# Two graph layers on one core: 24 closings of the first layer at other slots, the second layer's jobs one per slot in fours, and the first maximum over partitions taken on TensorE

### What is the reference?

```python
# layer 0: both adjacency arguments are adj
h = maximum(layernorm(x), 0)
x1 = einsum('bnf,nw->bwf', h, adj)
x2 = 2 * einsum('bnf,nw->bwf', x1, adj) - h
x = x + relu(stack([h, x1, x2, x1, x2]) @ Theta1 + bias)
# layer 1
h = einsum('bnf,fo->bno', maximum(layernorm(x), 0), w)
e = leaky_relu((h @ a_src)[:, :, None] + (h @ a_dst)[:, None, :], 0.2)
alpha = softmax(where(adj > 0, e, -inf))
x = x + einsum('bij,bjo->bio', alpha, h)
```

### What does the change do?

Closings 8 to 31, which had run four by four where their result tiles are done (slots 72 to 115), run one per slot in slots 106 to 129. The second layer's jobs come at the slot of their closing: in fours, one per slot, then four slots without, where they had come every second slot. To keep pace with this, several steps of the first attention batch stand some slots earlier: its maximum over the partitions goes through a transpose, a reduction and a matmul on TensorE and VectorE instead of GpSimd, its factors come at slot 213, its first three weight tiles at slots 218, 220 and 222, and the fourth at 224. ScalarE stages and copies (`stage_g`, `copy_ht`) ahead of its other steps of a slot. At the start the load of Theta moves behind a second load of `x`. The diff:

```diff
@@ -76,6 +76,7 @@
 MASKS = {0: 0, 1: 1, 4: 2, 10: 3}
 MASK_BLOCK = ((0, 0), (0, 1), (1, 1), (1, 0))
 APART = 10
+CLOSE_LATE = 98
 HOMES = (dict(Z11=2, Z21=1, Z12=5, Z22=4, R12=0, R11=3, R22=2, R21=1),
          dict(Z11=3, Z21=1, Z12=0, Z22=2, R12=5, R11=4, R22=3, R21=1))
 ADDS = (0, 1, 1, 2, 1, 2, 1)
@@ -109,6 +110,8 @@
 def closing_slot(i):
 
     group, m = divmod(i, TILES)
+    if TILES <= i < JOBS:
+        return CLOSE_LATE + i
     return done_slot(7 * (group // 4) + CLOSING[group % 4], m) + m % MT
 
 
@@ -119,7 +122,7 @@
 
 def c_slot(v):
 
-    return closing_slot(JOBS + v) + v % MT
+    return closing_slot(JOBS + v)
 
 
 def parts_slot(n, k):
@@ -218,6 +221,9 @@
         span = sb("span", [P, 2])
         rq = sb("rq", [P, 2, 2, NT])
         rden = sb("rden", [P, NT])
+        ones = sb("ones", [2, P])
+        top = sb("top", [2, 1])
+        top_diag = sb("top_diag", [2, 2])
         ps = ctx.enter_context(nc.psum_tensor("ps", [P, 8, 512], F32))
         PS_T, PS_Z2, PS_Z1, PS_Z0 = 4, 5, 6, 7
         PS_TC, PS_G = 5, (6, 7)
@@ -289,6 +295,9 @@
         x1_in = [sem(f"x1_in{e}") for e in range(2)]
         own_max = sem("own_max")
         all_max = sem("all_max")
+        own_turned = sem("own_turned")
+        top_ready = sem("top_ready")
+        top_spread = sem("top_spread")
         passed = sem("passed")
         guard = sem("guard")
         r_done = sem("r_done")
@@ -475,7 +484,7 @@
 
             for j in range(4):
                 load_x(j)
-                if j == 0:
+                if j == 1:
                     sp.dma_start(th[:, :, :], theta.rearrange("(m f) o -> f m o", f=D)).then_inc(theta_in, DMA)
                     sp.dma_start(bias_b[:, :], bias.partition_broadcast(P)).then_inc(theta_in, DMA)
             for c in range(Q):
@@ -505,11 +514,11 @@
                 for t in range(NT):
                     if c == (202, 208, 217, 225)[t // NW] + t % NW:
                         load_mt(t)
-                if c == 215:
+                if c == 211:
                     for e in range(2):
                         sp.wait_ge(g_out[e], NT // 2 * DMA)
                     sp.dma_start(g[0], g_v[0, 0]).then_inc(g_in[0], DMA)
-                if c == 218:
+                if c == 214:
                     sp.wait_ge(ds_out, DMA)
                     sp.dma_start(s_b[0], s_v[0, 0].partition_broadcast(P)).then_inc(s_in[0], DMA)
                 if c == 230:
@@ -638,11 +647,9 @@
                     pool.wait_ge(pad_ready, 1)
                     for e in range(2):
                         pool.dma_start(pad_dram[e], pad).then_inc(stored[e], DMA)
-                if s == 210:
+                if s == 206:
                     store_ds(0)
-                if s == 212:
-                    reduce_max(0, 0)
-                if s == 230:
+                if s == 228:
                     reduce_max(1, 1)
             store_ds(1)
 
@@ -772,7 +779,7 @@
             nc.scalar.activation(eps_root[:, :], eps_t[:, :], ACT.Sqrt)
 
             for s in range(-7, LAST + NT):
-                if 0 <= s + 3 < LAST:
+                if 0 <= s < LAST - 3:
                     high(s + 3)
                 for n in (0, 7):
                     for m in range(TILES):
@@ -788,33 +795,35 @@
                 for k in range(TILES):
                     if parts_slot(0, k) == s:
                         high_part(0, k)
+                for v in range(JOBS):
+                    if c_slot(v) == s - 7:
+                        stage_g(v)
+                for v in range(JOBS):
+                    if c_slot(v) == s - 6:
+                        copy_ht(JOBS + v, c_bank(v))
                 for j in range(JOBS):
                     if project_slot(j) == s + 2:
                         normalise(j)
                 for j in range(JOBS):
                     if project_slot(j) == s + 3:
                         deviation(j)
-                for v in range(JOBS):
-                    if c_slot(v) == s - 6:
-                        copy_ht(JOBS + v, c_bank(v))
-                for v in range(JOBS):
-                    if c_slot(v) == s - 3:
-                        deviation(JOBS + v)
+                if s < 0 <= s + 3:
+                    high(s + 3)
                 for n in range(1, PRODUCTS):
                     for k in range(TILES):
                         if parts_slot(n, k) == s:
                             high_part(n, k)
                 for v in range(JOBS):
-                    if c_slot(v) == s - 7:
-                        stage_g(v)
+                    if c_slot(v) == s - 3:
+                        deviation(JOBS + v)
                 for v in range(JOBS):
                     if c_slot(v) == s - 4:
                         normalise(JOBS + v)
-                if s == 209:
+                if s == 205:
                     stage_ds(0, PS_TC)
-                if s == 220:
+                if s == 213:
                     factor(0, 0)
-                if s == 235:
+                if s == 234:
                     factor(0, 1)
             stage_ds(1, PS_G[1])
 
@@ -957,6 +966,18 @@
                 nc.vector.reduce_max(dm[:, e, 0:1], g[e][:, :, D], AX.X).then_inc(own_max, 1)
                 nc.vector.tensor_reduce(dm[:, e, 1:2], g[e][:, :, D], AX.X, ALU.min, negate=True).then_inc(own_max, 1)
 
+            def top_of_all():
+
+                dve.wait_ge(own_turned, 1)
+                nc.vector.reduce_max(top[:, :], ps[0:2, PS_TC, 0:P], AX.X).then_inc(top_ready, 1)
+                dve.wait_ge(top_ready, 2)
+                nc.vector.tensor_scalar(top_diag[:, :], ident[0:2, 0:2], top[:, 0:1], None, ALU.mult).then_inc(top_ready, 1)
+
+            def keep_top():
+
+                dve.wait_ge(top_spread, 1)
+                nc.vector.tensor_copy(dm[:, 0, 2:4], ps[:, PS_TC, 0:2]).then_inc(all_max, 1)
+
             def clip(i, e):
 
                 b = i * 2 + e
@@ -1039,6 +1060,7 @@
             dve.sem_inc(batch_out, 2)
             nc.vector.memset(span[:, 1:2], 0.0).then_inc(span_done, 1)
             nc.vector.memset(eps_t[:, :], EPS).then_inc(set_up, 1)
+            nc.vector.memset(ones[:, :], 1.0).then_inc(top_ready, 1)
 
             for s in range(-7, LAST + NT):
                 for n in range(PRODUCTS):
@@ -1081,32 +1103,37 @@
                 if s == 31:
                     dve.wait_ge(w_done, 2)
                     nc.vector.tensor_copy(w_ext[:, D:D + 2], ps[:, PS_Z2, 0:2]).then_inc(set_up, 1)
+                if s == 209:
+                    own(0, 0)
+                if s == 210:
+                    top_of_all()
+                if s == 211:
+                    keep_top()
                 if s == 212:
-                    own(0, 0)
-                if s == 219:
                     clip(0, 0)
-                if s == 222:
+                if s == 215:
                     scale(0, 0)
-                if 222 <= s < 222 + NW:
-                    u = s - 222
+                if s in (218, 220, 222):
+                    u = s // 2 - 109
                     dve.wait_ge(chunk_used, LAST - TILES + 2 * u + 2)
                     weights(0, 0, 0, range(u, u + 1))
-                elif 222 + NW <= s < 222 + NT:
-                    jj, u = divmod(s - 222, NW)
+                if s == LAST:
+                    dve.wait_ge(chunk_used, LAST)
+                if LAST <= s < LAST + NT - NW + 1:
+                    jj, u = divmod(s - LAST + NW - 1, NW)
                     weights(0, 0, jj, range(u, u + 1))
-                if s == 229:
+                if s == 228:
                     own(0, 1)
+                if s == 233:
+                    clip(0, 1)
                 if s == 235:
-                    clip(0, 1)
-                if s == 237:
                     scale(0, 1)
-                if s >= 222 + NT:
-                    u = s - 222 - NT
+                if s >= LAST + NT - NW + 1:
+                    u = s - (LAST + NT - NW + 1)
                     weights(0, 1, 0, range(u, u + 1))
                 for v in range(JOBS):
                     if c_slot(v) == s - 2:
                         residual(v)
-            weights(0, 1, 0, range(NW - 2, NW - 1))
             finish(0, 0, False)
             weights(0, 1, 0, range(NW - 1, NW))
 
@@ -1164,7 +1191,7 @@
                 if half:
                     pe.wait_ge(g_staged, JOBS)
                 else:
-                    pe.wait_ge(ht_ready, JOBS + 18)
+                    pe.wait_ge(ht_ready, JOBS + 16)
                 nc.tensor.transpose(ps[:, bank, 0:P], ds_keep[:, :, :, :].rearrange("p k b t -> p (k b t)"),
                                     ident[:, :]).then_inc(ds_turned, 1)
 
@@ -1245,8 +1272,10 @@
                 for v in range(JOBS):
                     if c_slot(v) == s - 6:
                         project_c(v)
-                if s == 209:
+                if s == 205:
                     pe.wait_ge(ds_staged, 1)
+                if s == 213:
+                    pe.wait_ge(all_max, 1)
```

(10 more changed lines are left out.)

### What does the profiler show before the change?

The page is one execution under the profiler, slowest core; times in us unless marked ns, Lnnn a source line. Parts: engine busy times, 40 slices in busy tenths (PEclk is TensorE's granted clock), DMA queues, the critical chain, the costliest instruction groups (busy, mean ns, idle before and its releaser), DMA issues. The chain is left out here.

```text
span 1280.4 us, 21882 instructions
## 1 busy us (share of the span) xinstructions
PE 1231.8 (96%) x8069; PEld 1109.2 (87%) x8069; DVE 896.2 (70%) x1502; ACT 465.5 (36%) x1031; POOL 382.2 (30%) x380
## 2 busy tenths in 40 slices
PE   5999999999988899999999998999999999999997
PEld 4998988888766688888788876999999999999997
DVE  5655567777558734985767877977787777777773
ACT  6778663323222333563336665331101010101101
POOL 4544455546667410325213334320000000000000
PEclk9999999999999999999999999999999999999999
DMA  8999998889998833669858999334040321304011
GB/s 215 239 223 221 232 247 272 277 261 202 265 281 278 266 106 97 206 202 263 196 157 264 332 321 305 100 116 135 1 133 10 122 81 50 125 6 132 0 34 33
DMA packets 216772, 224.28 MB, mean 175 GB/s; under 512 B 79792, under 2 KB 148304, under 8 KB 215664
## 3 DMA queue, kind: packets, MB, share of 16 engines
q1 hardware_dynamic: 204416, 182.04, 50.8%
q0 software_dynamic: 12272, 41.18, 9.1%
HBM read 147.39 MB, written 67.39 MB: 168 GB/s over the span
## 5 line engine op out<-in xcount | busy, mean ns | idle before, releaser
L1218 PE MATMUL ps<-g,wt 128*128 128x129 f32 (+1 forms) x4096 | 466.3, 277 | 3.1 <-DVE blocks L900 3.0
L1218 PEld LDWEIGHTS ps<-g,wt 128*128 128x128 f32 x4096 | 463.5, 193 | 4.8 <-DVE blocks L900 3.3
L1201 PE MATMUL ps<-parts,a_hi 128*128 128x512 f32 x896 | 360.6, 402 | 18.5 <-DVE a_lo L851 11.2
L1203 PE MATMUL ps<-parts,a_lo 128*128 128x512 f32 x896 | 350.8, 391 | 0.0
L1202 PE MATMUL ps<-parts,a_hi 128*128 128x512 f32 x896 | 350.0, 391 | 0.0
L851 DVE TENSOR_TENSOR a_lo<-a_raw,a_hi 128x512 fp32r<-128x512 f32 x224 | 188.4, 843 | 165.4 <-ACT a_hi L668 164.3
L668 ACT ACTIVATE a_hi<-a_raw 128x512 fp32r<-128x512 f32 x224 | 141.1, 630 | 316.5 <-PE ps L1203 171.4
L1201 PEld LDWEIGHTS ps<-parts,a_hi 128*128 128x128 f32 x896 | 169.1, 189 | 59.8 <-DVE a_lo L851 16.0
L1203 PEld LDWEIGHTS ps<-parts,a_lo 128*128 128x128 f32 x896 | 168.9, 188 | 36.5
L1202 PEld LDWEIGHTS ps<-parts,a_hi 128*128 128x128 f32 x896 | 169.5, 189 | 31.9
L988 DVE SCALAR_TENSOR_TENSOR wt<-a_raw,rq,mt 128x2048 f32<-128x2048 f32 x64 | 149.4, 2349 | 42.7 <-PE ps L1218 42.7
(11 more groups left out here) (85 smaller groups left out, 773.0 us busy)
## 6 DMA issues: line engine op xcount, KB each, us to landing
a_raw<-in_adj SPq DMA_DIRECT2D x160, 256.0 KB, 3.8
xt<-in_x SPq DMA_DIRECT2D x64, 256.0 KB, 4.3
z_scratch<-z_st POOLq DMA_DIRECT2D x64, 256.0 KB, 3.9
zin<-z_scratch SPq DMA_DIRECT2D x64, 256.0 KB, 4.3
sum_scratch<-a_raw SPq DMA_DIRECT2D x64, 256.0 KB, 4.9
a_raw<-sum_scratch SPq DMA_DIRECT2D x64, 256.0 KB, 3.5
xt<-in_adj SPq DMA_DIRECT2D x48, 256.0 KB, 4.4
g<-g_scratch SPq DMA_DIRECT2D x8, 1040.0 KB, 8.2
```

Of the source, the lines that this page charges most:

```text
L1201: nc.tensor.matmul(acc(n, m), a_hi[:, q, mm, :], hi, start=k == 0, stop=False)
L1203: last = nc.tensor.matmul(acc(n, m), a_lo[:, q, mm, :], hi, start=False, stop=k == TILES - 1)
L1218: last = nc.tensor.matmul(ps[:, t // PER, col:col + GC], wt[:, u, P * t:P * (t + 1)], g[e][:, jj * NW + u, 0:GC], start=opens, stop=True, ...
```

### How fast was the old version?

| what | value |
|---|---|
| time, median of 3 runs | 1282.42 us (1281.72 to 1282.64) |
| the profiled execution: its time, its span | 1282.1 us, 1280.4 us |
| busy: TensorE, VectorE, ScalarE, GpSimd | 1231.8, 896.2, 465.5, 382.2 us |
| granted TensorE clock (share of full speed), mean | 0.993 |
| granted clock in 360 to 380, in 440 to 460 us | 0.91, 0.91 |
| granted clock in 795 to 800, in 800 to 805 us | 0.76, 0.56 |
| share of the DMA engines, rate, in 400 to 420 us | 0.89, 293 GB/s |
| TensorE busy in 900 to 1280 us | 372.66 of 380 us |

### What was predicted before the run?

TensorE was taken to set the end, busy 1231.8 of 1280.4 us. From 1282.4, less 10 (closings) and 6 (passage to attention), plus 5.5 (shared bank) and 3 (fours), came about 1275 us, range 1265 to 1285.

### What happened to the run time?

Change in run time: +0.88%.

The changed kernel takes 1294.99 us (median of 5 runs, 1291.93 to 1297.42), the kernel before 1282.45 (median of 5, 1281.72 to 1284.96) beside it: a ratio of 1.0088, 95% interval 1.0066 to 1.0109. It is slower by 0.9%, where 1275 us had been forecast. The profiled execution took 1296.26 us with a span of 1294.5 us (before: 1282.1 and 1280.4).

What follows compares the result with a forecast made beforehand.

Steps and rivals of the forecast that it cites:

- a loss of 2.5 us: Second layer and passage to attention: 5.5 us lost to the shared bank and 3 to the fours, 6 given back.
- 10 us for the closings: Between 340 and 460 us: about 8 of TensorE's 11.2 us waiting for low parts back, and 2 from the clock.
- The fours by themselves: Jobs in successive slots: four normalisations, copy and staging on ScalarE make TensorE wait some 0.4 us seven times, 3 us.
- The step that failed: Preparing attention earlier: only a gain at slot 224 counted, 4 us idle time and 2 by clock; no cost named.
- The start stays as it is: At the kernel's start: no change expected, and no term for it in the sum.
- The passage to attention: Around slot 224: 4 us of TensorE's idle time back and 2 us by the clock, 6 us in the sum.
- The bank that projections and transposes share after slot 223: After slot 223: a transpose waits for the previous projection's staging, about 1.1 us some five times, 5.5 us lost.

### Why was the prediction wrong?

Measured was 0.9% slower (1294.99 against 1282.45 us); forecast was 1275 us.

In what follows a slot is TensorE's work on one chunk of the adjacency, 224 in all, and attention comes behind the last. A job is the second layer's work on one tile: statistics on VectorE, normalisation on ScalarE, a transpose on TensorE, ScalarE's copy `ht` of it, a projection on TensorE that reads `ht`, and ScalarE's staging of the result. A four is four jobs in successive slots. Losses of a stretch are against the kernel before.

- **The main cause of the outcome.** The second layer's jobs one per slot, in fours, with the steps of the first attention batch among them, cost 13.7 us between slot 136 and the first attention matmul: 285.6 us before, 299.3 with the change. With only this part of the change left out, that stretch took 285.1 us and the kernel 1281.05 us (the kernel before beside it: 1284.61). Taken by the medians, this part is worth 1.2%, some 15 us. The prediction took it for a loss of 2.5 us, and this decided its direction: with its 10 us for the closings and 15 us lost here, the time rises even with the start left alone.

- **The fours by themselves: the right kind, less than half the size.** The prediction priced a four at 0.4 us, 3 us for seven. Slots 136 to 184 and slots 184 to 205 each hold two fours and none of the steps that prepare attention. They lost 1.8 us each in the changed kernel, so 0.9 to a four, and 2.7 each in the kernel before with only its jobs put in fours, so 1.4 to a four. In the changed kernel the first projection in each of the two stretches waits 0.96 us for `ht`. The prediction laid such waits to ScalarE's normalisation, copy and staging in one slot. In these two places no staging stands ahead of the copy, but a normalisation that had itself waited some 0.4 us for VectorE's statistics.

- **The step that failed: the steps that prepare attention, moved in among the fours, were put at no cost.** The prediction counted only what they would give back at the passage to attention. With jobs every second slot TensorE had no wait for `ht` from slot 136 on; with one job per slot a long step of an engine that a job needs reached TensorE. The chain for the factors of attention is this, ScalarE at slot 213 of the changed kernel:

```profile
767.09 1.65 ACT L696 ACTIVATE h<-xt,nmr,rstd 128x128 f32<-128x128 f32 x4
768.76 1.28 ACT L765 ACT_TABLE_LOAD   x1
770.05 0.32 ACT L765 ACTIVATE rq<-g,dm 128x16 f32<-128x16 f32 x1
...
770.85 1.98 ACT L773 ACTIVATE s_b<-s_b,dm 128x2048 f32<-128x2048 f32 x1
772.74 0.61 ACT L675 ACTIVATE a_hi<-a_raw 128x512 fp32r<-128x512 f32 x1
773.26 0.57 ACT L705 ACTIVATE ht<-ps 128x512 f32<-128x512 f32 x1
773.85 1.28 ACT L687 ACT_TABLE_LOAD   x1
```

  and TensorE waits for that copy, with the clock down behind it (the timeline, then the windows: TensorE's busy time first, the granted clock third from the end):

```profile
773.89 1.61 PE L1184 MATMUL ps<-w_ext,ht 128*128 128x130 f32 x8 [3.48 <-ACT ht L705]
```

```profile
770.00:775.00 5.00, 1.52 (x9) 1.11 (x8) 0.69 (x1) 4.94 (x8) 0.00 (x0) 0.94 0.53 194
775.00:780.00 5.00, 5.00 (x22) 4.28 (x21) 2.80 (x4) 4.99 (x15) 0.00 (x0) 0.71 0.44 125
```

  The factors take from 768.76 to 772.74 us, and `ht` of the first job of a four comes behind them: slots 213 to 222 lost 5.5 us. In slots 205 to 213 the staging of the turned rows of scores (`ds_row`), at the end of ScalarE's slot, stood behind two normalisations that waited for VectorE's statistics; TensorE waited 3.9 us for it and the stretch lost 4.9. Slot 222 lost 3.7, with a wait of 2.1 us for `ht` and a granted clock of 0.66 in the 5 us around it. The Trainium skill, page "ScalarE: Activation LUTs", section "What ACT_TABLE_LOAD costs", tells that such a load is an instruction of the engine itself; the trace agrees, with 1.28 us for each of the two.

- **Where these two steps stand matters, but they are not the whole of it.** With the rows staged ahead of ScalarE's other steps and the factors at slot 217, not 213, the changed kernel took 1290.01 us, a ratio of 1.0046 to the kernel before and not 1.0088, so some 5 us less. The two waits nearly went (8.7 us for 12.8 in slots 205 and 206, 8.2 for 13.6 in 214 and 215), but 2.0 us came back in slots 207 to 212 and 4.1 in slot 221, behind the scaling of `g` on VectorE.

- **"The start stays as it is": wrong, 6 us.** The change also reorders ScalarE's list at the start. The high part of the first chunks went behind the normalisations on ScalarE, and VectorE's low part and normalisation factors then wait for ScalarE in turns; the first adjacency matmul started at 30.8 us, not 24.8. With only this order put back it started at 26.0 us and the kernel took 1288.7 us, a ratio of 1.0037 and not 1.0088. With the start as before the change would still have been slower, so this step alone did not turn the forecast.

- **The closings: right in the waits and the sum, not in the clock.** The prediction expected 8 us from TensorE's waits for the low parts of adjacency chunks and 2 from the clock; alone, the moved closings brought 1274.85 us, a ratio of 0.9930 (0.9914 to 0.9947), about 9 us. In 300 to 500 us these waits fell from 11.2 to 2.5 us in the trace after. The granted clock rose from 0.91 to 1.00 in 360 to 380 us, but fell from 0.91 to 0.83 in 440 to 460, and its mean in 340 to 460 is 0.97 before and after. The gain is real and was outweighed.

- **The passage to attention: the 6 us came, and the slot before took 3.7 back.** TensorE's two waits of 2.84 and 3.03 us at slot 224 did go, and from slot 223 to the first attention matmul took 5.5 us, not 9.5. The clock of 0.56 in the first 5 us of attention went too: its first 32 records took 3.74 us, not 6.12. That attention to the end still took 481.1 us against 480.8 fits with four waits of 0.85 us for the shared bank that lie in it. Slot 222 lost 3.7 us: its copy `ht` came behind a normalisation for whose statistics ScalarE had waited 3.13 us, and on VectorE those stood behind a residual and a weight tile of 2.34 us.

- **The bank that projections and transposes share after slot 223: right.** Five transposes waited 0.85 us each for the staging of the projection just before, 4.2 us in all where 5.5 had been forecast.

What stays open: how the 5.5 us of slots 213 to 222 divide between ScalarE's factors and the clock behind the wait was not tried apart, nor was slot 222. The new order of the steps that prepare attention was not run with the jobs every second slot, so what it costs without the fours is not known.

### What carries over to other kernels?

Before work on in-order engines is packed closer, list every other step in the same slots, above all long and rare ones (table loads, factors, reductions, stagings): with the slack between jobs gone, each can come onto the path of the engine that sets the end. Reordering one engine's list also reorders the waits of its partners; where two engines feed each other, as with high part, low part and normalisation here, a step moved back by one place can make them go in turns. Cut a trace at the starts of the slots and compare stretch by stretch: it dated a gain of 6 us, a loss of 6 and a loss of 14 that the single total hides.

### What was not expected of the hardware?

Around its maximum over the partitions (0.37 us by the record) GpSimd stood idle for 7.38 us ahead of it and 8.10 us ahead of the addition of a z tile that follows, in the kernel before with only its jobs put in fours. For the first of the two the trace names nothing that it waited for. In the second the z tile was on its way: its load was issued at 773.38 us and landed at 782.2, and the addition began at 785.81. In the kernel before the two idle times are 6.50 and 7.29 us, and the profile puts the second down to the load of the z tile. The Trainium skill, page "GPSIMD Engine Reference", section "Instruction dispatch", tells that the first call to freshly loaded code pays a load of about 6 us that no instruction of the profile shows; the idle times ahead of the maximum (6.50 and 7.38 us) agree with that. Whether the way back to an ordinary addition pays it too, these two traces cannot tell apart from the wait for the z tile.

In the changed kernel TensorE's single waits of 3.89 us (slot 205) and 3.48 us (slot 214) lie ahead of stretches of 5 us in which the granted clock was 0.69 (735 to 740 us, with the end of the wait in it) and 0.71 (775 to 780), so that such a wait costs more than it lasts. Slots 214 and 215 took 13.6 us with the wait of 3.48 us, and 8.2 us without it when the factors stood at slot 217: 5.4 us for a wait of 3.48.
